# Loading and splitting v's weights in another order, with loads of v, wo and x spread over the heads

**Profile.** How to read it: one execution, slowest core, us unless ns; L and a number is a source line. 1 busy time by engine, 2 the same in 40 slices (tenths; PEclk the granted TensorE clock), 3 DMA queues, 4 the chain that set the end, 5 groups by cost and what they waited for, 6 DMA issues and landing times.

```text
span 1021.9 us, 13965 instructions
## 1 busy us (share of the span) xinstructions
PE 955.9 (94%) x4843; PEld 796.1 (78%) x4843; DVE 651.9 (64%) x1069; ACT 410.6 (40%) x1003; POOL 275.8 (27%) x250
## 2 busy tenths in 40 slices
PE   6999999999996979897897999999999899999995
PEld 5888888888885767786786898989889777677773
DVE  6877678666665453643575788878878658843331
ACT  5336453333332222211653555465455405324442
POOL 1353334433430113001121221221222003043364
PEclk9999999999998989999898999999999999999998
DMA  7554545545544524557646366275372329465579
GB/s 258 201 203 175 199 154 207 201 175 200 208 175 162 175 87 160 177 199 268 224 154 236 110 237 233 107 256 193 150 255 81 131 66 370 166 235 189 168 183 252
DMA packets 86643, 193.75 MB, mean 190 GB/s; under 512 B 8592, under 2 KB 29328, under 8 KB 85168
## 3 DMA queue, kind: packets, MB, share of 16 engines
q1 hardware_dynamic: 79024, 177.54, 48.6%
q0 software_dynamic: 4784, 12.58, 5.3%
q10 hardware_dynamic: 2768, 2.75, 0.8%
HBM read 121.74 MB, written 71.11 MB: 189 GB/s over the span
## 4 chain that ended last, share of the span: by engine, by line
PE 48%; DMA 6%; DVE 3%; issue 1%; ACT 1%; SPq 1%; ACTq 0%; DVEq 0%
PE ps_job L778 6%; PE ps_job L780 6%; PE ps_job L779 6%; PE ps_score L946 5%; PE ps_attn L974 5%; PE ps_attn L1209 4%; DMA kq_s<-kq 3%; PE ps_turn L960 2%; PE ps_job L1218 2%; DMA y_slots<-y_out 2%; DMA v_all<-v_out 1%; PE ps_turn L1193 1%; PE ps_attn L891 1%; PE ps_attn L890 1%; PE ps_attn L888 1%
## 5 line engine op out<-in xcount | busy, mean ns | idle before, releaser
L702 POOL TENSOR_TENSOR score_bias<-mask_bias,pos_bias 128x1024 f32<-128x1024 f32 x32 | 77.4, 2420 | 319.2 <-DMA pos_bias<-pbias_dram 135.7
L1264 ACT ACTIVATE probs<-probs,neg_max 128x128 f32<-128x128 f32 x256 | 99.5, 392 | 115.2 <-DVE neg_max L1753 115.2
L946 PE MATMUL ps_score<-kq_s 128*128 128x128 f32 x512 | 65.7, 284 | 9.1 <-DMA kq_s<-kq 9.1
L670 POOL TENSOR_TENSOR w_sum<-w_raw 128x256 f32<-128x256 f32 x30 | 23.6, 788 | 180.4 <-PE ps_score L822 77.0
L946 PEld LDWEIGHTS ps_score<-kq_s 128*128 128x128 f32 x512 | 62.8, 200 | 9.7 <-DMA kq_s<-kq 9.5
L974 PE MATMUL ps_attn<-pT,v_s 128*128 128x128 f32 x512 | 62.9, 276 | 1.9 <-issue 1.6
L1209 PE MATMUL ps_attn<-ew_s,xbT 128*128 x248 | 62.1, 380 | 0.9 <-ACT xbT L1254 0.9
L974 PEld LDWEIGHTS ps_attn<-pT,v_s 128*128 128x128 f32 x512 | 60.0, 193 | 2.5 <-issue 1.8
L1750 DVE TENSOR_TENSOR probs<-ps_score,score_bias 128x512 f32<-128x512 f32 x64 | 43.7, 683 | 26.8 <-PE ps_score L946 13.7
L1209 PEld LDWEIGHTS ps_attn<-ew_s,xbT 128*128 128x128 f32 x248 | 44.6, 190 | 20.4 <-issue 15.0
L1254 ACT ACTIVATE w_hi<-w_sum 128x1024 fp32r<-128x1024 f32 x30 | 31.8, 1061 | 56.2 <-POOL w_sum L675 56.2
(11 more groups left out here) (462 smaller groups left out, 2616.2 us busy)
## 6 DMA issues: line engine op xcount, KB each, us to landing
kq<-st SPq DMA_DIRECT2D x32, 1024.0 KB, 4.2
kq_s<-kq SPq DMA_DIRECT2D x64, 512.0 KB, 5.8
v_s<-v_all SPq DMA_DIRECT2D x8, 2048.0 KB, 10.1
w_raw<-wa_dram SPq DMA_DIRECT2D x31, 512.0 KB, 5.6
v_all<-st SPq DMA_DIRECT2D x24, 512.0 KB, 3.8
y_slots<-ones SPq DMA_DIRECT2D x32, 256.0 KB, 4.6
wo_raw<-wo_dram SPq DMA_DIRECT2D x8, 1024.0 KB, 7.5
ew_s<-ew_dram SPq DMA_DIRECT2D x4, 2048.0 KB, 11.4
```

The source lines that it names most:

```text
L702: nc.gpsimd.tensor_tensor(score_bias[:], mask_bias[:], pos_bias[:, i % 2].unsqueeze(1).broadcast_to([P, B, P]), ALU.add).then_inc(bias_rea ...
L946: last = nc.tensor.matmul(ps_score[half][:, cols(b)], kq_s[:, i % 2, 1, tok], kq_s[:, i % 2, 0, tok], start=True, stop=True)
L1264: last = nc.scalar.activation(probs[i % 2][:, half, b], probs[i % 2][:, half, b], ACT.Exp, bias=neg_max[:, i % 2, half, b:b + 1], accum_ou ...
```

**Timings so far.**

- median of 3 runs: 1020.64 us (1018.5 to 1021.11)
- the profiled execution: 1023.67 us, of which the span of the core is 1021.9 us
- granted TensorE clock, mean over the span: 0.972 of full
- PE busy: 955.9 us (94%)
- DVE busy: 651.9 us (64%)
- ACT busy: 410.6 us (40%)
- POOL busy: 275.8 us (27%)
- bytes moved by DMA: 193.75 MB, mean 190 GB/s

**Reference program.**

```python
x = rmsnorm(hidden, ln_weight)
h_q, h_k, h_v = x @ w_q.T, ctx @ w_k.T, ctx @ w_v.T        # 1024 x 512 @ 512 x 4096 each
score = softmax(einsum('bqhd,bkhd->bhqk', h_q, h_k) + position_bias, masked)
attn = einsum('bhqk,bkhd->bqhd', score, h_v)                # 32 heads
x = x + g_xattn * (hidden + attn @ w_out.T)                 # gated residual
x = x + g_ffn * (shared_ffn(x) + top2_of_16_experts(x))     # behind a norm and a router
```

**Modification.**

- **v's first weights.** A11 and A21 are loaded into places of q's and k's raw weights as soon as the raw weights of steps 30 and 31 have been split and summed; A22 and A12 follow at the end of step 30; all four stand ahead of step 30's store on SP. `wv_in` becomes two semaphores: A11 and A21 count on the second, A12 and A22 on the first, and pairs 1 and 2 alternate.
- **The first sums.** POOL makes S3 and then S1 = S2 + A11; DVE makes S2 = A22 - S3 and S4 = A12 - S2. The low part of A11 stands between these two and no longer waits for the sums; the low part of S2 stands ahead of step 31's last two additions.
- **The next pairs.** Their loads no longer wait for `wv_split`. The first two parts (A11, S2) are split in step n = 2 of the pair before, on DVE both in n = 2 (A11 was in n = 1), on ACT S2 in n = 2 at the step's start (was at its end).
- **Stage A to heads.** `v_out` gets a place of its own; the wait of ACT ahead of the first `take_v` stays. `load_v(0)` is issued ahead of the last step's store instead of behind it. `load_wv_last(1)` goes behind the first head's `load_kq` and `load_pos`, `load_wo(0)` to head 2.
- **Heads.** From the second group on, `load_v(g+1)` goes from j = 0 to j = 1 and `load_wo(g)` to j = 2, each behind that head's `load_kq`; `x_res` goes from head 28 to 29, behind its `load_kq`. On DVE the split of `wv_last(1)` goes from ahead of the heads into head 0, that of `wo` from j = 1 to j = 3 (in the last group to head 30), and the eight `add_residual` from behind the last head to ahead of its `take_attn_lo`.

The core of the diff:

```diff
-        v_out = place("v_out", [P, 2, D], F32, at_s)
+        v_out = place("v_out", [P, 2, D], F32, at_attn + 2 * T * 4)
...
+                if s == KQ - 2:
+                    for block, step in ((A11, KQ - 2), (S3, KQ - 1)):
+                        sp.wait_ge(w_split, 3 + step)
+                        sp.wait_ge(w_summed, 4 * (step + 1 - NPLAIN))
+                        load_wv(0, [block])
+                    sp.wait_ge(a_psum, prod(s, 7))
+                    load_wv(0, [A22, A12])
                 store_kq(s)
-                if s == KQ - 2:
-                    sp.wait_ge(a_psum, prod(s, 7))
-                    load_wv(0)
...
                         sp.wait_ge(a_psum, prod(v_step(u, 0) - 1, 7))
-                        sp.wait_ge(wv_split, 7 * (u + 1))
-                        load_wv(u + 1)
+                        load_wv(u + 1, [S3, A22, A11, A12])
...
+                    if v_step(u, n) == STEPS - 1:
+                        sp.wait_ge(a_psum, prod(STEPS - 1, 7))
+                        load_v(0)
                     store_v(u, n)
-            sp.wait_ge(a_psum, prod(STEPS - 1, 7))
-            load_v(0)
-            sp.wait_ge(wv_last_split, 1)
-            load_wv_last(1)
-            load_wo(0)
             for i in range(H):
...
+                if i == 0:
+                    sp.wait_ge(wv_last_split, 1)
+                    load_wv_last(1)
                 if i == 1:
                     load_v(1)
+                if i == 2:
+                    load_wo(0)
...
-                if j == 0 and g:
-                    if g + 1 < NG:
-                        sp.wait_ge(attn_psum, 2 * i)
-                        load_v(g + 1)
+                if j == 1 and 0 < g < NG - 1:
+                    sp.wait_ge(attn_psum, 2 * G * g)
+                    load_v(g + 1)
+                if j == 2 and g:
...
+            def sum_wv_first():                                  # POOL
+                raw = v_raws[0]
+                pool.wait_ge(wv_in[1], 32)
+                nc.gpsimd.tensor_tensor(raw[S3][:], raw[A11][:], raw[S3][:], ALU.subtract).then_inc(wv_summed, 1)
+                pool.wait_ge(wv_summed, 2)
+                nc.gpsimd.tensor_tensor(raw[S1][:], raw[S2][:], raw[A11][:], ALU.add).then_inc(wv_summed, 1)
...
-                        for k in ((), (0,), (1,), (3,))[n]:      # DVE, low_wv(u + 1, k)
+                        for k in ((), (), (0, 1), (3,))[n]:
...
+                    for t in range(B):                           # head 31
+                        add_residual(t)
                 take_attn_lo(i)
+                if i == 0:
+                    split_wv_last(1)
...
-                if j == 1:
+                if j == 3 and g < NG - 1 or i == H - 2:
                     split(wo_hi[g % 2][:], wo_lo[g % 2][:], wo_raw[g % 2][:], wo_in, 16 * (g + 1), wo_split)
```

More of the change, by code:

```diff
@@ L216, in build @@
         w_raw, w_hi, w_lo, w_sum = [], [], [], []
[L217 to L222, removed]
+        at += C * T * 4
+        for n, (raw, at) in enumerate(((at_wo, at_wo + T * 4), (at + 14 * HALF_C * P * 4, at))):
+            w_raw.append(place(f"w_raw{n}", [P, 4, HALF_C, P], F32, raw))
+            w_hi.append(place(f"w_hi{n}", [P, 7, HALF_C, P], F32R, at))
+            w_lo.append(place(f"w_lo{n}", [P, 7, HALF_C, P], F32R, at + 7 * HALF_C * P * 4))
+            w_sum.append(place(f"w_sum{n}", [P, 7, HALF_C, P], F32, at + 7 * HALF_C * P * 4))
+        assert raw + T * 4 == at_qk
         block_size = HALF_C * D * 4
[L226 to L227 removed]
+        assert block_size == T * 4
+        at_raw = [[at_xT + 2 * block_size, at_wo + block_size, at_wo + 2 * block_size, at_xT, at_xT + block_size,
+                   at_qk - block_size, at_wo + 3 * block_size],
                   [at_v + n * block_size for n in range(7)]]
@@ L232, in build @@
                 for n, some in enumerate(at_raw)]
-        at_hi = [at_xT + n * block_size for n in (4, 5, 6, 3, 7)] + [at_attn + n * block_size for n in range(3, 8)]
+        v_first = place("v_first", [P, HALF_C, D], F32, at_wo)
+        v_raws = [[v_first] + v_raw[0][1:], v_raw[1], v_raw[0]]
+        assert len(v_raws) == PAIRS
+        at_hi = [at_xT + n * block_size for n in (4, 5, 6, 3, 7)] + [at_attn + n * block_size for n in range(3, 7)] + [at_wo]
         assert len(at_hi) == HI_PLACES
@@ L498, in store_v, with load_wv @@
                                  st[:, s % 2, r].rearrange("p (c k) -> p c k", c=2)).then_inc(kq_stored[s % 2], 16)
[L500 to L505, removed]
+            def load_wv(u, blocks):
+                for block in blocks:
+                    r, d = {A11: (0, 0), A12: (0, 1), S3: (1, 0), A22: (1, 1)}[block]
+                    sp.dma_start(v_raws[u][block][:], wv[2 * u + r][:, HALF_C * d:HALF_C * (d + 1)])\
+                      .then_inc(wv_in[(u + (u == 0 and block in (A11, S3))) % 2], 16)
             def load_wv_last(n):
@@ L1777, in add_out, with add_residual @@
                 V.tensor_tensor(acc[:, t], ps_job[t % 2][:], acc[:, t], ALU.add).then_inc(o_added, 1)
+            def add_residual(t):
+                dve.wait_ge(o_added, B * (NG - 2) + t + 1)
+                V.scalar_tensor_tensor(out=acc[:, t], in0=acc[:, t], scalar=gain[:, 0:1], in1=x_res[:, t],
+                                       op0=ALU.mult, op1=ALU.add).then_inc(residual_added, 1)
             bias_and_max(0)
@@ L1798, in _ @@
                         add_out(g - 1, t)
-                if j == 1:
+                if i == H - 2:
+                    dve.wait_ge(gain_done, 1)
+                    dve.wait_ge(x_res_in, 16)
+                if j == 3 and g < NG - 1 or i == H - 2:
                     split(wo_hi[g % 2][:], wo_lo[g % 2][:], wo_raw[g % 2][:], wo_in, 16 * (g + 1), wo_split)
-            def add_residual(t):
-                V.scalar_tensor_tensor(out=acc[:, t], in0=acc[:, t], scalar=gain[:, 0:1], in1=x_res[:, t],
-                                       op0=ALU.mult, op1=ALU.add).then_inc(residual_added, 1)
-            dve.wait_ge(gain_done, 1)
-            dve.wait_ge(x_res_in, 16)
-            dve.wait_ge(o_added, B * (NG - 1))
-            for t in range(B):
-                add_residual(t)
             def w12_lo_part(buf, count):
```

50 lines of the change are left out of this document (26 added, 24 removed).

**Outcome.** Change in run time: -3.6%.

| | before | after |
|---|---|---|
| median | 1020.88 us (1018.5 to 1023.14, 4 runs) | 984.11 us (982.18 to 985.06, 4 runs) |
| profiled execution, its span | 1023.67, 1021.9 | 982.18, 980.5 |
| granted TensorE clock, mean | 0.972 | 0.990 |
| PE busy | 955.9 (94%) | 946.0 (96%) |

The ratio is 0.9638 (95% interval 0.9611 to 0.9664): 36.8 us less by the medians, 41.5 by the two profiled executions. 981 was forecast, with 973 to 991 as the range.

A forecast was written before the change was run, and what follows sets the result against it. PE, busy nearly throughout, was taken to bound the kernel through its waits, with DVE bounding step 32. Terms summing to 39.0 took the profiled 1023.67 to 984.7; 3.0 less for the median gave 981 us, range 973 to 991.

The forecast's parts named there:

- step 32: v's first step: earlier weights remove PE's first wait, POOL's S1 and DVE's S4 run one after the other; 7.2 us gained.
- step 34: Pair 1's earlier loads and sums no longer hold DVE, so PE's wait goes; 17.74 - 9.52 = 8.2 us gained.
- steps 36 to 43: The same edit removes the second wait for `st`, pair 2's sums; 6.6 us gained.
- stage A to the heads: Store lands behind `v_s`, so PE waits some 6.5 us at the third `project_v`; 1.8 us gained, 0.7 to 3.
- head 5: Head 6's keys stand ahead of `v_s` and `wo`, so their wait goes; 8.4 us gained.
- head 29: Keys stand ahead of x's 2 MB and `wo`: 9.90 instead of 14.32; 4.4 us gained.
- split of `wo`: Split at j = 3 has little room before PE's output product; 0.1 a group, six groups, 0.7 us lost.
- behind the last head: Eight residuals move into DVE's idle time, PE's wait for `acc` goes; 3.1 us gained, 2.0 to 3.7.
- rival 2: Loads of pair 1 or 2 land late, a wait stands in steps 34 or 38; 985 to 996 us, chance 0.12.
- Rival 1: Stage A to heads: store lands early despite `v_s` ahead, PE doesn't wait for third piece; 973 to 979 us, chance 0.15.
- Rivals 3 and 4: PE waits for `wo`'s split at j = 3: 987 to 993 us, chance 0.10; or so long it's above 1024, 0.03.

The follow-up runs named there:

- e4: Changed kernel with S1 of v's first pair made on DVE, between the low part of A11 and S4, instead of on POOL; 980.56 us.
- e5: Changed kernel with the loads of pairs 1 and 2 waiting again for `wv_split`; 983.87 us.
- e6: Changed kernel with the next pair's low part of A11 back in step n = 1 and high part of S2 at the end of n = 2; 984.03 us.
- e1: Changed kernel with ACT's wait for stage A's last store moved from ahead of the first `project_v` piece to ahead of the first copy into pT; 981.6 us.
- e2: Changed kernel with ACT's wait moved to the first copy into pT and SP's order store, keys, first `keep_v`, `v_s`, second `keep_v`; 977.1 us.
- e3: Changed kernel with the load of `v_s` back behind the last store, ACT's wait for the store kept; 984.85 us.
- e10: Changed kernel with the eight residual additions back behind the last head's low parts; 987.0 us.
- e9: Changed kernel with `v_s` and `wo` loads back at j = 0 in groups 2 to 6, still spread in the second and last group; 991.16 us.

**Why the prediction was right, point by point.**

| step of the sum | forecast | measured | how |
|---|---|---|---|
| step 32 | 7.2 | 7.16 | 21.76 - 14.60 |
| step 34 | 8.2 | 8.21 | 17.74 - 9.53 |
| steps 36 to 43 | 6.6 | 6.4 | to the first score, 82.58 - 76.15 |
| stage A to the heads | 1.8 | 2.5 | 32.23 - 29.77 |
| head 5 | 8.4 | 8.39 | 18.30 - 9.91 |
| head 29 | 4.4 | 4.41 | 14.32 - 9.91 |
| split of `wo` | -0.7 | -0.2 | heads 6 to 28, 228.54 - 228.74 |
| behind the last head | 3.1 | 3.15 | 12.16 - 9.01 |
| sum | 39.0 | 40.0 | |

- **Step 32.** The first product doesn't wait, as forecast, and the mechanism is the one given: POOL's S1 and DVE's sum run one after the other (e4). The wait of 2.30 at the second product isn't named in the text; it follows from its order of DVE. e4 takes 1.07 of it away. That the term fits to 0.04 is luck: untouched, this step differs by 0.6 between profiles.
- **The next pairs.** The size was right and so was "issued, landed, summed": the loads went at 327.8 and POOL began at 338.94, where the text has 328.5 and 338.8. Two small errors cancel there: the issue came 0.7 sooner and the landing took 11.1 instead of 10.3. But the text counted margins of 3 to 4.5 us to DVE's asking and rested rival 2 on them. DVE isn't PE: e5 and e6 show that PE bears DVE's being held for 5.4 us. Rival 2 was less likely than I made it.
- **Stage A to the heads.** What the text rests on, landings in order of issue on the one queue, held in e1, e2 and e3, and PE's wait stood at the third piece (5.5 for 6.5). The store's landing at 453.5 is 12.3 behind the first score, where 476.7 - 463.6 = 13.1 was forecast. That is about the 0.7 by which the term was small, but the stage differs by 1.1 between profiles that leave it alone, so the sizes agree no closer than that. Rival 1 is out. The 1 MB of `wo` and of `wv_last` moved as well, and no run separates them from the order of store and `v_s`.
- **Heads.** Both windows came as forecast. The split of `wo` in head 12, in the timeline after:

```profile
597.75 2.29 DVE L1576 TENSOR_TENSOR wo_lo<-wo_raw,wo_hi 128x2048 fp32r<-128x2048 f32 x1
...
600.14 0.47 PE L800 MATMUL ps_job<-wo_hi,attn_even_lo 128*128 128x512 f32 x1
```

  It is done at 600.04, 0.1 before PE's first output product, and that head takes 10.02 instead of 9.91. Heads 8, 12, 16, 20, 24 and 28 all take 10.01 or 10.02: the 0.1 of the forecast, in each of six groups. The table's -0.2 is smaller because heads 19 and 23 were already longer before (10.03 and 10.15). Rivals 3 and 4, a split that PE waits for, didn't come. The coupling of the split with `load_wo` was not in the text; it costs nothing as the change was made, so the sum didn't suffer.
- **Behind the last head.** Right; e10 gives it back.
- **The sum and the median.** By the traces 41.4 us went, 40.0 of them in the places named; the rest is the start (0.6) and the end (0.7), which the change doesn't touch. By the medians it is 36.8: the profiled execution of before lay 2.8 above its median and that of after 1.9 below, so the two traces show 4.7 more than the medians. The text took both executions to lie 3.0 above their medians. That 39.0 and 40.0 lie so close is thus in part the choice of these two executions; against the medians the forecast is 3 us too low, and no run shows in which stage the medians lose it.
- **Slips in the working.** The waits of the earlier trace rows add to 38.2, not 38.3; 0.1 in six groups is 0.6, not 0.7; and 984.7 less 3.0 is 981.7, not 981. The low end of step 32 is wrong: A22 and A12 landing at 323.3 put S2 4.2 behind 319.1, so the same chain ends at 341.2, a gain of 3.0 and not 4.2. None of them decides anything: S2 didn't wait for its load.

**What to carry to other kernels.**

When all loads share one queue, as here, price each small transfer that an engine waits for by the bytes issued ahead of it, and look who waits for the next one: here the wait went from the store to the first and then to the second `keep_v`, and only tiles enough to need none of them ended it. Two edits that each suffice look useless when undone one at a time; undo both. And an edit that moves an operation also moves what waits for it on another queue: the split of `wo` cost PE 0.1 a group and, without the later load, held SP (e9).

**What the runs showed of the hardware that was not expected.**

- 256 KB landed 2.2 us after issue on a free queue (median of the `v_all<-v_out` transfers after), 13.6 behind 5 MB on the same queue (e1). The Trainium skill, page "DMA: Bandwidth & Descriptors", section "Queues, rings and completion order", says that descriptors of a ring are consumed in order; the landings in e1, e2 and e3 all agree, such as the store's 4.9 us with nothing ahead of it (e3).
- Where a sum of POOL and one of DVE met, both grew: 2.40 to 3.31 and 1.22 to 3.42. S1 began on POOL at 319.89, while DVE's low part of A11 ran until 320.95, and S4 ended 1.1 behind S1, so each stood for the other engine and then did its own work. Made on DVE alone the two take 1.22 each (e4), so handing one to POOL made the pair longer.
- A wait of the same length did not always cost the clock: behind PE's 2.0 at the first addition of the last group the matmuls stood 0.43 apart before, and 0.23 apart, at 1.00, behind the 2.01 of e10. Behind 2.30 in step 32 it fell (0.88 after), and through step 32 of e4, with three waits of 0.7 to 1.25, it stayed at 1.00. What decides it between those is open.
